# Graph network on one core: the nodes' scale factors and the high and middle planes move from VectorE to ScalarE, and two activations run on whole groups of tiles

### What does this kernel compute?

```python
h = jnp.maximum(_layernorm(x), 0.0)
x = x + _L0_gnn_ref(h, ...)              # edge network, max over the edges of a node
h = jnp.maximum(_layernorm(x), 0.0)
x = x + leaky_relu((segment_sum((h * norm_src)[src], dst) * norm_dst) @ W + b, 0.01)
h = jnp.maximum(_layernorm(x), 0.0)      # two hops, each with a mean over the edges
g = relu(concat([h, segment_sum(h[src] * inv_deg[dst], dst)]) @ W1 + b1)
x = x + concat([g, segment_sum(g[src] * inv_deg[dst], dst)]) @ W2 + b2
h = jnp.maximum(_layernorm(x), 0.0)
x = x + h @ W_self.T + b_self + segment_sum(h[col] * edge_weight, row) @ W_neigh.T + b_neigh
```

### Which lines change?

ScalarE multiplies the sums by the factors, one activation per tile (7 per group), two groups ahead. It also makes the high and the middle plane (one copy of 448 elements each); VectorE keeps the two subtractions, which now wait for ScalarE by semaphores, one group later each. VectorE adds the bias bank by bank as before, and leaky relu with the addition to x (gcn) and relu (hop1) run once per group. The names of the semaphores of the last layer's loop change with this, and their counts start at 42 (3 times 14).

```diff
-            def planes(g):
-                ts = slice(g * NT, (g + 1) * NT)
-                h, rest, high, mid = H[:, ts, :], M[:, ts, :], hi_mid[:, ts, 0:D], hi_mid[:, ts, D:2 * D]
-                chain(e.tensor_copy(high, h))
-                chain(e.tensor_tensor(rest, h, high, ALU.subtract))
-                chain(e.tensor_copy(mid, rest))
-                e.tensor_tensor(low[:, ts, :], rest, mid, ALU.subtract).then_inc(sem("planed"), 1)
+            def rest_of_high(l, g):
+                ts = slice(g * NT, (g + 1) * NT)
+                e.wait_ge(sem("highs"), l * NGROUPS + g + 1)
+                e.tensor_tensor(M[:, ts, :], H[:, ts, :], hi_mid[:, ts, 0:D], ALU.subtract).then_inc(sem("rests"), 1)
+            def low_plane(l, g):
+                ts = slice(g * NT, (g + 1) * NT)
+                e.wait_ge(sem("middles"), l * NGROUPS + g + 1)
+                e.tensor_tensor(low[:, ts, :], M[:, ts, :], hi_mid[:, ts, D:2 * D], ALU.subtract).then_inc(sem("planed"), 1)
+            def plane_steps(l, g, lag):
+                if 0 <= g - lag < NGROUPS:
+                    rest_of_high(l, g - lag)
+                if 0 <= g - lag - 1 < NGROUPS:
+                    low_plane(l, g - lag - 1)
...
-            for g in range(NGROUPS + 1):
+            for g in range(NGROUPS + 3):
+                plane_steps(0, g, 2)
                 if g < NGROUPS:
                     update0(g)
-                if g:
-
+                if 0 < g <= NGROUPS:
                     norm_rest(e, chain, 1, g - 1)
                     ts = slice((g - 1) * NT, g * NT)
-                    chain(e.tensor_tensor(H[:, ts, :], H[:, ts, :], bcast(stat["nsrc"][:, ts]), ALU.mult))
-                    planes(g - 1)
+                    e.tensor_tensor(H[:, ts, :], H[:, ts, :], bcast(stat["nsrc"][:, ts]), ALU.mult).then_inc(sem("normed"), 1)
...
             def take_gcn(p, t, n):
-                h, xs = H[:, t, :], X[:, t, :]
-                chain(e.tensor_tensor(h, p, brow3(bias["gcn"][:, :], n), ALU.add))
+                return e.tensor_tensor(H[:, t, :], p, brow3(bias["gcn"][:, :], n), ALU.add)
+            def take_hop1(p, t, n):
+                return e.tensor_tensor(H[:, t, :], p, brow3(bias["hop1"][:, :], n), ALU.add)
+            def rest_gcn(h, xs):
                 chain(e.scalar_tensor_tensor(out=h, in0=h, scalar=0.01, in1=h, op0=ALU.mult, op1=ALU.max))
-                return e.tensor_tensor(xs, xs, h, ALU.add)
-            def take_hop1(p, t, n):
-                h = H[:, t, :]
-                chain(e.tensor_tensor(h, p, brow3(bias["hop1"][:, :], n), ALU.add))
-                return e.tensor_scalar(h, h, 0.0, None, ALU.max)
+                chain(e.tensor_tensor(xs, xs, h, ALU.add))
...
-            def nodes(l, name, factor, take, norm):
-                e.wait_ge(sem("agg_in"), 16 * l)
-                for g in range(NGROUPS + 2):
-                    if g < NGROUPS:
-                        ts = slice(g * NT, (g + 1) * NT)
-                        chain(e.tensor_tensor(M[:, ts, :], M[:, ts, :], bcast(stat[factor][:, ts]), ALU.mult))
-                        e.sem_inc(sem("aggregated"), 1)
-                    if g and g - 1 < NGROUPS:
+            def nodes(l, name, take, norm):
+                for g in range(NGROUPS + 5):
+                    if l < 3:
+                        plane_steps(l, g, 2 if norm is None else 3)
+                    if 0 < g <= NGROUPS:
+                        ts = slice((g - 1) * NT, g * NT)
                         mm_vector(e, name, g - 1, D, take)
+                        if name == "gcn":
+                            rest_gcn(H[:, ts, :], X[:, ts, :])
                         if norm is None:
-                            planes(g - 1)
+                            e.tensor_scalar(H[:, ts, :], H[:, ts, :], 0.0, None, ALU.max).then_inc(sem("normed"), 1)
                         else:
                             norm_vector(e, chain, g - 1)
-                    if g > 1 and norm is not None:
+                    if 1 < g <= NGROUPS + 1 and norm is not None:
                         norm_rest(e, chain, norm, g - 2)
-                        if l < 3:
-                            planes(g - 2)
-                        else:
-                            e.sem_inc(sem("table_made"), 1)
+                        e.sem_inc(sem("normed" if l < 3 else "table_made"), 1)
...
+            def high_plane(l, g):
+                ts = slice(g * NT, (g + 1) * NT)
+                e.wait_ge(sem("normed"), (l + 1) * NGROUPS + g + 1)
+                e.activation(hi_mid[:, ts, 0:D], H[:, ts, :], ACT.Copy).then_inc(sem("highs"), 1)
+            def middle_plane(l, g):
+                ts = slice(g * NT, (g + 1) * NT)
+                e.wait_ge(sem("rests"), l * NGROUPS + g + 1)
+                e.activation(hi_mid[:, ts, D:2 * D], M[:, ts, :], ACT.Copy).then_inc(sem("middles"), 1)
+            def scale_sums(factor, g):
+                for t in range(g * NT, (g + 1) * NT):
+                    last = e.activation(M[:, t, :], M[:, t, :], ACT.Copy, scale=stat[factor][:, t:t + 1])
+                last.then_inc(sem("aggregated"), 1)
...
                 dense_scalar(e, l - 1)
-                for g in range(NGROUPS + 1):
+                factor, lag = "ndst" if l == 1 else "inv", 1 if norm is None else 2
+                e.wait_ge(sem("agg_in"), 16 * l)
+                for g in range(2):
+                    scale_sums(factor, g)
+                for g in range(NGROUPS + 4):
                     if g < NGROUPS:
                         mm_scalar(e, name, g)
-                    if g and norm is not None:
+                    if l < 3 and 0 <= g - lag - 1 < NGROUPS:
+                        middle_plane(l, g - lag - 1)
+                    if norm is not None and 0 < g <= NGROUPS:
                         norm_scalar(e, norm, g - 1)
+                    if l < 3 and 0 <= g - lag < NGROUPS:
+                        high_plane(l, g - lag)
+                    if g + 2 < NGROUPS:
+                        scale_sums(factor, g + 2)
```

More of the change, by code:

```diff
@@ L1079, in body4 @@
                     b = i * R + r
-                    wait(e, "messages", (i * R + (r - R + 1)) * NF)
+                    wait(e, "highs", (i * R + (r - R + 1)) * NF + 3 * NGROUPS)
                     gate(e)
@@ L1542, in add_bias @@
                 chain(e.tensor_tensor(X[:, :, :], X[:, :, :], brow3(bias[name][:, :], TILES), ALU.add))
-            def nodes(l, name, factor, take, norm):
-                e.wait_ge(sem("agg_in"), 16 * l)
-                for g in range(NGROUPS + 2):
-                    if g < NGROUPS:
-                        ts = slice(g * NT, (g + 1) * NT)
-                        chain(e.tensor_tensor(M[:, ts, :], M[:, ts, :], bcast(stat[factor][:, ts]), ALU.mult))
-                        e.sem_inc(sem("aggregated"), 1)
-                    if g and g - 1 < NGROUPS:
+            def nodes(l, name, take, norm):
[4 more added lines that the diff above has]
+                        ts = slice((g - 1) * NT, g * NT)
                         mm_vector(e, name, g - 1, D, take)
+                        if name == "gcn":
+                            rest_gcn(H[:, ts, :], X[:, ts, :])
                         if norm is None:
-                            planes(g - 1)
+                            e.tensor_scalar(H[:, ts, :], H[:, ts, :], 0.0, None, ALU.max).then_inc(sem("normed"), 1)
                         else:
                             norm_vector(e, chain, g - 1)
-                    if g > 1 and norm is not None:
+                    if 1 < g <= NGROUPS + 1 and norm is not None:
                         norm_rest(e, chain, norm, g - 2)
-                        if l < 3:
-                            planes(g - 2)
-                        else:
-                            e.sem_inc(sem("table_made"), 1)
-            nodes(1, "gcn", "ndst", take_gcn, 2)
+                        e.sem_inc(sem("normed" if l < 3 else "table_made"), 1)
+            nodes(1, "gcn", take_gcn, 2)
             dense_vector(e, 1)
-            nodes(2, "hop1", "inv", take_hop1, None)
+            nodes(2, "hop1", take_hop1, None)
             dense_vector(e, 2, add_bias)
-            nodes(3, "hop2", "inv", take_add, 3)
+            nodes(3, "hop2", take_add, 3)
             e.wait_ge(sem("bins_tensor"), 1)
@@ L1617, in body4 @@
                     for q, cols in enumerate(FILLQ):
-                        wait(e, "messages", b * NF + (q + 1 - NF))
+                        wait(e, "highs", b * NF + (q + 1 - NF + 3 * NGROUPS))
                         gate(e)
@@ L1648, in body4 @@
                     for q, cols in enumerate(FILLQ):
-                        wait(e, "messages", b * NF + (q + 1))
+                        wait(e, "highs", b * NF + (q + 1 + 3 * NGROUPS))
                         gate(e)
@@ L1653, in body4 @@
                     for q, cols in enumerate(FILLQ):
-                        wait(e, "middles", b * NF + (q + 1))
```

(16 more changed lines are left out.)

### Where does the old version spend its time?

One profiled execution on the slowest core, in us unless ns is written; L12 is line 12 of the kernel. 1 busy time (PEld: TensorE's weight loads), 2 busy tenths in 40 slices (PEclk: granted clock), 3 DMA queues, 4 the chain that ended last, 5 costly groups with the idle time before them and its releaser, 6 DMA issues. The chain is left out here.

```text
span 14385.3 us, 285255 instructions
## 1 busy us (share of the span) xinstructions
PE 7309.5 (51%) x96792; PEld 5290.3 (37%) x96792; DVE 9170.4 (64%) x18447; ACT 5834.6 (41%) x10200; POOL 7813.4 (54%) x7194
## 2 busy tenths in 40 slices
PE   2266666666666646996999799600000000000355
PEld 1255555555555533553555555400000000000355
DVE  5488888888888884335333333466666666666575
ACT  0144444444444434774677477432222222222000
POOL 5677777777777751110111011377777777777300
PEclk9866666666666668997999899755555555555676
DMA  7333333333333328664866766322222222221585
GB/s 313 125 115 115 113 117 110 116 111 118 109 118 109 118 86 287 196 196 161 270 197 186 268 195 196 117 67 65 67 62 65 65 64 65 64 65 60 170 255 181
DMA packets 1267102, 1969.49 MB, mean 137 GB/s; under 512 B 255577, under 2 KB 986558, under 8 KB 1261425
## 3 DMA queue, kind: packets, MB, share of 16 engines
q1 hardware_dynamic: 861601, 1047.59, 24.0%
q10 hardware_dynamic: 172928, 612.08, 10.8%
q0 software_dynamic: 231664, 297.80, 7.7%
HBM read 1155.02 MB, written 815.55 MB: 137 GB/s over the span
## 5 line engine op out<-in xcount | busy, mean ns | idle before, releaser
L633 POOL DMA_INDIRECT RF<-tab_edge_b,idx x3125 | 3549.9, 1136 | 1029.5 <-issue 947.5
L1180 POOL DMA_INDIRECT records<-RF,idx x3125 | 3141.8, 1005 | 984.5 <-issue 984.5
L686 DVE TENSOR_TENSOR HM<-iota_b,eqw 128x2048 bf16<-128x2048 bf16 x2000 | 2204.3, 1102 | 344.8 <-PE bk L1865 198.0
L1739 ACT ACTIVATE X<-bk 128x392 uint8<-128x392 f32 x4000 | 1783.3, 495 | 1564.3 <-PE bk L1865 1546.1
L877 POOL DMA_INDIRECT agg<-RF,lastT x372 | 520.6, 1399 | 3209.9 <-ACT RF L819 3119.1
L1865 PE MATMUL bk<-HM 128*64 128x98 bf16 x32000 | 1581.3, 247 | 1310.0 <-ACT X L1739 661.2
L1865 PE MATMUL kp<-HM,ident_b 128*64 128x98 bf16 x6250 | 281.5, 283 | 3793.5 <-DVEq L1642 3793.5
L777 PE MATMUL tp<-HM,RF 128*64 128x512 bf16 x12276 | 2117.6, 383 | 91.0 <-ACT HM L729 66.3
L1865 PEld LDWEIGHTS bk<-HM 128*64 128x64 bf16 x32000 | 1237.2, 134 | 1657.4 <-issue 1575.6
L1865 PEld LDWEIGHTS kp<-HM,ident_b 128*64 128x64 bf16 x6250 | 261.5, 168 | 3814.5 <-issue 3814.5
L783 PE MATMUL om<-HM,RF 128*64 128x512 bf16 x6138 | 1422.2, 382 | 0.0
(11 more groups left out here) (364 smaller groups left out, 15242.4 us busy)
## 6 DMA issues: line engine op xcount, KB each, us to landing
dst_f<-counts SPq DMA_DIRECT2D x465, 512.0 KB, 3.8
RF<-first_rows SPq DMA_DIRECT2D x250, 800.0 KB
counts<-X ACTq DMA_DIRECT2D x250, 784.0 KB
RF<-records SPq DMA_DIRECT2D x220, 784.0 KB
crow<-counts SPq DMA_DIRECT2D x279, 512.0 KB, 3.8
records<-RF ACTq DMA_DIRECT2D x2, 57680.0 KB, 214.4
first_rows<-RF ACTq DMA_DIRECT2D x25, 4000.0 KB, 49.4
edge_rows<-RF ACTq DMA_DIRECT2D x125, 800.0 KB
```

Of the source, the lines that this page charges most:

```text
L633: e.indirect_dma_start(out=ring[:, r, j, :], out_offset=None, in_=table[:, :], in_offset=bass.IndirectOffsetOnAxis(ap=idx[:, r, j:j + 1], ...
L686: return e.tensor_tensor(to[:, 0:n, :].rearrange("p k (q h) -> p k q h", h=2), iota_b[:, 0:m].rearrange("p (q h) -> p q h", h=2).unsqueeze ...
L1180: e.indirect_dma_start(out=records[:, :], out_offset=bass.IndirectOffsetOnAxis(ap=idx2[:, r, j:j + 1], axis=0), in_=msgs[MSG_OF[r]][:, j, ...
L1739: e.activation(staged[u].rearrange("p (r k) -> p r k", k=P)[:, :, k:k + 4], bk[s % 2][:, 0:4 * TILES].rearrange("p (k r) -> p r k", k=4), ...
```

### How long did it take before?

| what | us |
|---|---|
| time, median of 3 runs | 14387.95 (14383.14 to 14405.51) |
| the profiled execution's own time | 14387.05 |
| its span | 14385.3 |
| VectorE busy over the span | 9170.4 (64%) |
| GpSimd busy | 7813.4 (54%) |
| TensorE matmul busy | 7309.5 (51%) |
| ScalarE busy | 5834.6 (41%) |
| 5314 to 5475, most of node stage 0: VectorE / ScalarE / TensorE busy | 138.82 / 12.16 / 12.87 of 161 |
| 6612.6 to 6760, node stage 1 | 134.91 / 21.47 / 51.65 of 147.4 |
| 7913 to 8050, node stage 2 | 76.01 / 38.23 / 109.70 of 137 |
| 9213 to 9300, part of node stage 3 | 58.73 / 14.04 / 55.25 of 87 |
| stage 0, the same operation of two groups (first of update0), starts | 5355.29 and 5365.38 |

### What was predicted before the run?

It took VectorE to bound stages 0 and 1, and TensorE stage 2 after the change, with stage 3 near TensorE's pace. Gains of 30, 9, 22 and 5 us made 66 us, giving 14,323 us, range 14,298 to 14,352.

### Did it help?

The kernel needs nearly the same time, 0.35% less.

| | before | after |
|---|---|---|
| median of 7 runs each, us | 14384.0 | 14336.2 |
| range, us | 14374.86 to 14405.51 | 14326.3 to 14345.06 |
| the profiled execution's own time | 14387.05 | 14345.06 |
| its span | 14385.3 | 14343.3 |

The ratio is 0.9965, with a 95% interval of 0.9953 to 0.9977: the change makes the kernel 47.8 us faster.

A forecast was written before the change was run, and what follows sets the result against it.

The forecast's parts named there:

- Stage 1 gains about 30 us, net of a new wait of 0.6 to 0.7 us for ScalarE's copy: Node stage 1: less multiply, casts and take work on VectorE, minus the wait, nets 2.2 us a group over 14 groups.
- Stage 0 gains 9 us, 0.65 us a group: Node stage 0, 10.09 us a group: two casts less on VectorE, against the same new wait for ScalarE's copy.
- Stage 2 gains 22 us, at 5.5 us a group: Node stage 2: sums scaled two groups ahead end TensorE's 1.23 us idle; 7.24 us a group falls by 1.7.
- Stage 3 gains 5 us: Node stage 3: it loses only the multiply and is near TensorE's pace, so 5 us.
- What VectorE saves in the stages reaches the end, the dense stages being untouched: Node stages lie in series with dense stages, which need all planes, so VectorE's savings in stages 0 and 1 count.
- The last layer's loop only has renamed semaphores: Last layer: its loop changes only in semaphore names; no gain or loss was counted there.
- The strongest way to slower: ScalarE delays TensorE's copies, stages 2 and 3 lengthen 3 us a group, gathers hold stage 0: near 14,430 us; slower 0.03.

### Why was the prediction right, and which of its steps missed?

The forecast was 14,323 us with a range of 14,298 to 14,352; the kernel takes 14336.2 us, 47.8 less than before. The direction and the main mechanism held, but the forecast gain of 66 us was too large, and several of its terms were off. That the time fell inside the range is in part luck: a loss of 10.7 us in the dense stages had no term, and the range was wide enough to hold it.

**The main cause of the measured gain** lies in the node stages 1 and 2. Stage 1 fell from 144.3 to 110.8 us because VectorE, which bounds it, has less to do: 7.50 us a group instead of 10.24. Stage 2 fell from 102.1 to 87.7 us because TensorE no longer waits for a multiply that VectorE did only after the planes: 5.94 us a group instead of 7.24. With the scaling alone moved to ScalarE, stage 2 took 87.9 us and stage 1 136.5; with the activations on whole groups as well, stage 1 took 121.4.

- *Stage 1 gains about 30 us, net of a new wait of 0.6 to 0.7 us for ScalarE's copy.* The mechanism held, and the size came out at 33.5 us by two errors that offset each other. A group gained 2.74 us, not 2.2: taking the products out (bias, leaky relu, addition to x) fell by 1.20 us (3.36 to 2.16), where 0.9 was expected, and the multiply was worth 0.77 us with its gap, not 0.66; the rest lies in shorter gaps. Against that the stage starts slower than expected: its first low plane comes 25.0 us after the first scaling instead of 18.8. The wait is 0.70 us, as estimated.
- *Stage 0 gains 9 us, 0.65 us a group.* The term was too large: 5.6 us. Two casts went and the wait of 0.64 us came, but then GpSimd's gathers, which VectorE had waited for twice, held it at every pair of groups (seven waits, 29.8 us), and a group still takes 9.92 us instead of 10.09; the rest of the 5.6 us comes at the start and the end of the stage. The gathers were counted only as a risk.
- *Stage 2 gains 22 us, at 5.5 us a group.* The mechanism held, the size did not: 14.4 us, 5.94 us a group. TensorE's own work was put at 5.2 us a group, but the trace of the kernel before had it: 7.24 less the idle 1.23 is 6.01, in which TensorE has matmuls all the time. After the change it is busy without a break (60.00 of 60 us) and a group takes 5.94 us, and so it does with the scaling alone moved. The start costs another 3.8 us, as ScalarE scales two groups (3.45 us) before its first copy.
- *Stage 3 gains 5 us.* Wrong in kind. VectorE and TensorE gained far more than expected there (7.97 to 5.94 us a group), and none of it reached the end: GpSimd puts down 98 tiles of rows in 133.5 us before and 133.3 us after, and the last layer waits for that. With the multiply back on VectorE in this stage alone, VectorE again took 7.96 us a group, the stage took 187.4 us against 187.7, and the kernel 14333.93 us.
- *What VectorE saves in the stages reaches the end, the dense stages being untouched.* This step had no term for what was given back: the three dense stages grew by 10.7 us in all (4.3, 3.2 and 3.2). In ScalarE's program the store that clears the records now stands behind the new plane copies. While the store runs beside the loads of a dense stage's slices, the DMA queues move 402 GB/s and TensorE is busy for 75 of 100 us. The store now starts 0.6 us ahead of the last low plane instead of 7.4, 6.1 and 6.5 us ahead in the three stages. With the store issued ahead of the last copies again, the dense stages were 9.5 us shorter in all and the kernel took 14324.47 us. My first explanation, that the first widening of counts had slipped behind the copies, was wrong: with that widening moved 14 us ahead of the last low plane, the dense stages stayed the same within 0.2 us.
- *The last layer's loop only has renamed semaphores.* Nothing in the two traces says otherwise (5029.2 and 5023.1 us), but this stretch does not stay fixed when only the node stages are edited: with the scaling alone moved it took 5046.3 us.

The terms that were missing or too large come to 3.4 us in stage 0, 7.6 in stage 2, 5 in stage 3 and 10.7 in the dense stages, against 3.5 us more than expected in stage 1: 66 less 23.2 is the 42.8 us by which the stages are shorter in the two traces (4061.2 to 4018.5 us, with rounding). The medians differ by 5 us more, which is within the scatter of the runs (14374.86 to 14405.51 us before, 14326.3 to 14345.06 after).

The move of the planes, which took the most code, is worth little in the stages where it acts. With them back on VectorE, and the rest of the change kept, the node stages 0 to 2 were 16.7 us longer and the dense stages 12.1 us shorter: 4.6 us in all in these stages. The whole kernel was 19.5 us slower than the changed one, most of it in the last layer, and no run shows whether that part belongs to the planes. The strongest way to slower, ScalarE holding TensorE back, did not come: the seven scalings of a group take 1.76 us, and in stage 2 TensorE is busy for 60.00 of 60 us.

### What carries over to other kernels?

Before counting what a faster engine saves in a stage, look for the queue that hands the stage's result on: here GpSimd's row placements took 133 us whatever the other engines did, and its gathers took over as soon as VectorE was faster. When work moves to an engine that also issues DMAs, look at what its program holds behind that work: a large store that started 5.5 to 6.8 us later against the last low plane cost 3.2 to 4.3 us in each stage it overlaps. Such a store deserves the earliest place there is: issued at the start of the node stages it took another 165 us off the changed kernel (14336.2 to 14170.8 us), over three times the gain of the change studied.

### What did the runs show of the hardware that was not expected?

The length of stretches whose work no edit touched differs between kernels: everything ahead of the first node stage took 5285.9 to 5301.8 us, and in the last layer the differences exceed what the runs of one kernel scatter. The last layer took 5020.2 to 5027.0 us in the profiled executions of the five kernels with the planes on ScalarE, 5029.2 in the one before, 5038.2 with the planes back on VectorE and 5046.3 with the scaling alone moved. The last two were timed ten times each and came out within 14348.99 to 14363.43 and 14372.97 to 14381.67 us. Part of it lies in the loop over the units of records; this is its first operation in the kernel with the scaling alone, then in the kernel before (the times are those of the first and the last start):

```profile
L1666 DVE CAST qtwice<-RF x220: 180/181/183, 13434.9 to 14248.7; 128x32 bf16<-128x32 f32 x110
```

```profile
L1671 DVE CAST qtwice<-RF x220: 180/181/183, 13456.1 to 14257.8; 128x32 bf16<-128x32 f32 x110
```

The loop takes 813.8 us in one and 801.7 in the other, with this operation as long in both. The scatters of the loop over the edges, ahead of it, take 4098.2 us from the first to the last in one and 4092.9 in the other. Why is open: these kernels differ in the engines' programs ahead of the last layer, but no run isolated that. A change of less than about 20 us in this kernel is therefore better judged by the stretch it acts in than by the whole time.

ScalarE's small activations overlap: 14 scalings of 64 elements ran in 3.45 us, 0.25 us each, although one is listed at 0.33 us. GpSimd's indirect transfers went out one every 1.4 us on average in both stages where they set the pace (98 in 135.6 and in 133.3 us, from the first to the start of the last).
